# A two-layer graph-attention kernel: the low half of p2 is formed by VectorE from PSUM instead of by GpSimd from SBUF

### Which function is being tuned?

```python
def layer0(h, adj, W_qk, W_v):                       # softmax over the nodes of a weighted row sum
    q, k = split(h @ W_qk.T); v = h @ W_v.T
    w = sum((q @ k.T) / 8 * adj, axis=-1, keepdims=True)
    return softmax(w, axis=1) * v

def layer1(X, A, Wv, bv, aw, ab, Wk, bk):            # graph attention, K = 3 hops
    Xw = X @ Wv + bv
    sj, si = Xw @ aw[:d, 0], Xw @ aw[d:, 0]
    a = A * exp(leaky_relu(sj[:, None, :] + si[:, :, None] + ab[0], 0.2))
    T = a / (sum(a, axis=-1, keepdims=True) + 1e-12)
    H = 0; Xk = X
    for k in range(3):
        H = H + Xk @ Wk[k] + bk[k]
        Xk = T @ Xk
    return relu(H)

x = x + layer0(relu(layernorm(x)), adj, ...)
x = x + layer1(relu(layernorm(x)), adj, ...)
```

### Which lines change?

VectorE subtracts p2_hi from p2 where p2 lies in PSUM, between its second bias addition and emax; GpSimd's subtraction is gone. ScalarE's copy p2s keeps the two logit columns only and no longer waits for the earlier pair's p2_lo. TensorE's two writers of CC, the products for the next p2 and the transpose of wcol, wait for p2_lo instead of p2_hi.

```diff
-    SJ, SI = D, D + 1
+    SJ, SI = 0, 1
...
-        p2s = sb("p2s", [P, G, PS])
+        p2s = sb("p2s", [P, G, PS - D])
...
@@ gpsimd, end of a step
-                if st.has(-3):
-
-                    pool.wait_ge(p2_hi_ready, st.done(-3))
-                    pool.tensor_tensor(out=p2_lo[:, :, :], in0=p2s[:, :, 0:D], in1=p2_hi[:, :, :].bitcast(F32),
-                                       op=ALU.subtract).then_inc(p2_lo_ready, 1)
...
@@ scalar
                     act.wait_ge(p2_done, st.done(-3))
-                    if st.has(-4):
-                        act.wait_ge(p2_lo_ready, st.done(-4))
-                    act.activation(p2s[:, :, :], CC[:, :, 0:PS], ACT.Copy).then_inc(p2_saved, 1)
+                    act.activation(p2s[:, :, :], CC[:, :, D:PS], ACT.Copy).then_inc(p2_saved, 1)
                     act.activation(p2_hi[:, :, :], CC[:, :, 0:D], ACT.Copy).then_inc(p2_hi_ready, 1)
...
@@ vector
                     add_bias(1)
                 if st.has(-3):
 
+                    dve.wait_ge(p2_hi_ready, st.done(-3))
+                    dve.tensor_tensor(out=p2_lo[:, :, :], in0=CC[:, :, 0:D], in1=p2_hi[:, :, :].bitcast(F32),
+                                      op=ALU.subtract).then_inc(p2_lo_ready, 1)
+
                     dve.wait_ge(exps_ready, st.done(-3))
                     dve.tensor_tensor(out=emax[:, :, :], in0=e1[:, :, :], in1=e2[:, :, :],
                                       op=ALU.max).then_inc(emax_ready, 1)
...
@@ tensor, products for the next p2
                     if st.has(-4):
-                        pe.wait_ge(p2_hi_ready, st.done(-4))
+                        pe.wait_ge(p2_lo_ready, st.done(-4))
...
@@ tensor, transpose of wcol
                     if st.has(-3):
-                        pe.wait_ge(p2_hi_ready, st.done(-3))
+                        pe.wait_ge(p2_lo_ready, st.done(-3))
                     pe.wait_ge(w_ready, st.done(0))
                     nc.tensor.transpose(CC[:, 1, 0:N], wcol[:, :], ident[:, :]).then_inc(wt_done, 1)
```

### Where does the old version spend its time?

One profiled execution on the slowest core, in us unless ns is written; L12 is line 12 of the kernel. 1 busy time (PEld: TensorE's weight loads), 2 busy tenths in 40 slices (PEclk: granted clock), 3 DMA queues, 4 the chain that ended last, 5 costly groups with the idle time before them and its releaser, 6 DMA issues.

```text
span 678.2 us, 14673 instructions
## 1 busy us (share of the span) xinstructions
PE 651.0 (96%) x4272; PEld 587.6 (87%) x4272; DVE 597.1 (88%) x2190; ACT 502.2 (74%) x1220; POOL 210.9 (31%) x476
## 2 busy tenths in 40 slices
PE   8799999999999999999999999999999999999886
PEld 7689989989988988988998998898898899899765
DVE  3789998999999999999999999999999999998873
ACT  4578777777777777877877777777777787787662
POOL 3343233223223323313323322322332332332340
PEclk8999999999999999999999999999999999999997
DMA  5222222221222222222222222123222222221101
GB/s 178 63 63 79 77 88 71 78 93 62 77 93 65 74 93 77 66 89 77 76 78 89 65 77 93 62 77 93 66 74 93 77 70 85 80 76 63 48 28 36
DMA packets 54441, 52.02 MB, mean 77 GB/s; under 512 B 3731, under 2 KB 54422, under 8 KB 54422
## 3 DMA queue, kind: packets, MB, share of 16 engines
q1 hardware_dynamic: 54422, 51.79, 24.2%
HBM read 35.00 MB, written 16.78 MB: 76 GB/s over the span
## 4 chain that ended last, share of the span: by engine, by line
PE 52%; DVE 29%; ACT 11%; issue 4%; DMA 1%; SPq 1%; POOL 1%; DVEq 0%; ACTq 0%; POOLq 0%
PE DD L595 14%; DVE emax L537 13%; PE CC L585 9%; PE A L585 7%; ACT e L387 7%; PE A L590 6%; DVE h_lo L560 5%; DVE alpha L544 5%; PE CC L590 5%; PE T L661 4%; PE A L701 4%; ACT e L388 3%; PE A L720 2%; DVE rsum L549 2%; DVE wmax L556 2%
## 5 line engine op out<-in xcount | busy, mean ns | idle before, releaser
L289 POOL TENSOR_TENSOR vareps<-mv,eps_c 128x4 f32<-128x4 f32 x68 | 13.5, 199 | 416.5 <-DVE mv L500 416.5
L585 PE MATMUL DD<-w_hi,h_hi 128*128 128x512 f32 x256 | 106.8, 417 | 0.0
L537 DVE TENSOR_TENSOR emax<-e 128x256 f32<-128x256 f32 x64 | 87.0, 1360 | 16.1 <-ACT e L388 16.1
L585 PE MATMUL DD<-w_lo,h_hi 128*128 128x512 f32 x256 | 100.9, 394 | 0.0
L353 ACT ACTIVATE tnat<-alpha,rinv 128x128 f32<-128x128 f32 x128 | 44.5, 394 | 68.3 <-DVE rinv L552 68.3
L585 PE MATMUL A<-w_hi,h_hi 128*128 128x384 f32 x256 | 92.2, 360 | 0.0
L585 PE MATMUL A<-w_lo,h_hi 128*128 128x384 f32 x256 | 86.7, 339 | 0.0
L370 ACT ACTIVATE qkvs<-A 128x768 f32<-128x768 f32 x64 | 52.0, 812 | 45.4 <-PE A L590 45.4
L590 PE MATMUL DD<-w_hi,h_lo 128*128 128x512 f32 x256 | 80.7, 396 | 0.0
L600 PE MATMUL T<-ident,xn 128*128 128x128 f32 x512 | 77.4, 274 | 1.1 <-ACT xn L397 1.1
L324 POOL TENSOR_TENSOR p_lo<-p2s,p_hi 128x512 fp32r<-128x512 f32 x64 | 76.6, 1196 | 0.0
(11 more groups left out here) (98 smaller groups left out, 1847.8 us busy)
## 6 DMA issues: line engine op xcount, KB each, us to landing
xs<-x_dram SPq DMA_DIRECT2D x64, 256.0 KB, 2.7
adjs<-adj_dram SPq DMA_DIRECT2D x64, 256.0 KB, 2.7
out_dram<-x1s SPq DMA_DIRECT2D x64, 256.0 KB, 2.2
w_f<-w_wk_dram SPq DMA_DIRECT2D x3, 256.0 KB, 4.1
w_f<-wv_t_dram SPq DMA_DIRECT2D x1, 256.0 KB, 3.9
wvt_f<-w1v_t_dram SPq DMA_DIRECT2D x1, 256.0 KB
w_f<-wqk_t_dram SPq DMA_DIRECT2D x1, 128.0 KB, 2.7
aw_f<-w_aw_dram SPq DMA_DIRECT2D x1, 2.0 KB
```

The source lines that it names most:

```text
L537: dve.tensor_tensor(out=emax[:, :, :], in0=e1[:, :, :], in1=e2[:, :, :], op=ALU.max).then_inc(emax_ready, 1)
L585: nc.tensor.matmul(out_, h_hi[:, c, g], w[:, c], start=(c == 0 and n == 0), stop=False)
```

### How long did it take before?

| | |
|---|---|
| time, median of 3 runs (lowest to highest) | 682.06 us (679.57 to 684.75) |
| span of the profiled execution, first to last instruction | 678.2 us |
| PE (TensorE matmul) busy | 651.0 us (96%) |
| DVE (VectorE) busy | 597.1 us (88%) |
| ACT (ScalarE) busy | 502.2 us (74%) |
| POOL (GpSimd) busy | 210.9 us (31%) |
| mean granted TensorE clock | 0.990 of full speed |
| chain that ended last, by engine | PE 52%, DVE 29%, ACT 11%, issue 4% |

### What was predicted before the run?

VectorE's stretch from emax to h_lo and TensorE's own work bound the kernel together. 1.67 - 0.47 = 1.2 us a step, over about 61 steps 73 us, less some 2 us at the end: 682 + 71 = 753 us, between 735 and 768.

### What happened to the run time?

Run time went up by 9.9%.

The changed kernel took 748.91 us (median of 4 runs, 748.44 to 750.45), the kernel before 682.19 us beside it: a ratio of 1.099, 95% interval 1.0957 to 1.1022.

What follows compares the result with a forecast made beforehand.

Steps and rivals of the forecast that it cites:

- new wait: TensorE's wcol transpose, and all later products behind it, wait for VectorE's p2_lo: 1.67 us a step.
- old wait: TensorE's wait for VectorE's h_lo, 0.47 us a step, which VectorE's lighter stretch from emax can take away.
- the forecast's way to a faster time: VectorE passes hb and p2_lo before TensorE reaches the wcol transpose; only h_lo's wait goes, 29 us: 653 us; over 1% faster 0.03.

### Why was the prediction right?

The forecast was 753 us, between 735 and 768; 748.9 us was measured, against 682.2 us for the kernel before. The main cause of the slowdown: TensorE's transpose of the layer-0 row sums writes into the PSUM tile that holds p2, so it now has to wait until VectorE has subtracted p2_lo out of it, and all products that stand behind the transpose in TensorE's program start later. TensorE's weight loads wait there for 93.1 us in 61 steps, 1.53 us each, where they used to wait 26.5 us for VectorE's h_lo; the difference, 66.6 us, is nearly all of the 70.4 us between the two profiled executions (66.7 us between the medians). With the transpose moved behind half of the next block of products, and VectorE's work unchanged, the kernel took 663.0 us, against 679.6 us for the kernel before. The mechanism was as forecast. That the size fits so closely is in part luck: the sum was a new wait less an old one, and both were put too high by about the same.

Point by point:

- *That TensorE waited for h_lo, the low half of layer 0's input with which VectorE's stretch from emax ends, and that this would go.* It did: the list of waits has none of those 26.5 us left.
- *That GpSimd's subtraction held up emax, and emax alone would need about 0.4 us.* It measured 417 ns. That GpSimd was the reason was shown in the old kernel itself: with GpSimd's subtraction cut to 4 columns, emax went from 1360 to 439 ns and the kernel to 658.2 us. In the old trace the subtraction runs from 407.60 to 408.80 and emax, begun at 407.62, ends 0.29 us after it. The Trainium skill (SBUF — State Buffer, "Who interferes with whom") says that a VectorE instruction with two inputs in SBUF contends with a GpSimd instruction that reads SBUF. Of two such instructions, the second one to issue "fully blocks" until the first finishes, says the Trainium skill (SBUF — State Buffer, "Summary: rules for kernel authors"). The trace agrees but for a remainder: emax, the later by 0.02 us, took 1.47 us, 1.05 more than alone, and the two overlap for 1.18 us.
- *That ScalarE's smaller copy would end no wait.* The copy fell from 584 to 155 ns, yet the exponentials still wait for TensorE's transposes, in the changed kernel 0.82 us a step against 0.39. No run had the old copy back in the changed kernel, so its share was read from the trace and not measured by itself.
- *That VectorE can't come to p2_lo earlier, since its chain begins with TensorE's own products of the same step.* It began 0.04 us after them (406.04 to 406.08) and ran with no idle time shown to the end of p2_lo. With p2_lo moved ahead of x1 (the layer-0 result) and of the second bias addition in VectorE's order, the wait fell to 0.41 us and the kernel to 680.4 us: the loss is set by what stands ahead of p2_lo in that order.
- *The size: 1.67 us of new wait less 0.47 us of old wait, 1.2 us a step.* The new wait measured 1.53 us. Most of the 0.14 us too much is the time that p2_lo adds behind the bias addition, taken as the 0.69 us of an instruction of the same form: it took 0.68 us, but it started 0.08 us before the recorded end of the addition, so it moved the end of the chain by 0.60 us. The rest is 0.02 us from p2_lo's end to the transpose (0.05 instead of 0.07), and 0.03 us by which the old transpose's load had started before the recorded end of the load ahead of it. The old wait was worth less than its record: with GpSimd's subtraction cut to 4 columns it was gone, and a step took 9.70 us against 10.04, 0.34 us less and not 0.47. From that 9.70, the step of the changed kernel (11.21) is 1.51 us longer and the old one 0.34, so the net is 1.17 us against the 1.2 forecast: the two errors, 0.16 and 0.13 us, cancel. For the same reason the forecast's way to a faster time, 653 us with only the old wait gone, was too low: the kernel with the small subtraction took 658.2 us.

So the two effects are apart: with the new wait almost hidden (a step of 9.81 us) the move is a gain of 2.4%, and with it a loss of 9.9%.

### What carries over to other kernels?

Whoever moves a reader of a PSUM tile to another engine also moves the moment at which the tile comes free: look for the next writer of that tile, see when it stands in its engine's order, and add up what the new reader has to do before it comes to the read. A small instruction (here one transpose) at the head of a long block of products makes the whole block wait for its semaphore; putting it where the semaphore will have been raised, or nearly so, turned 749 us into 663 here. And an elementwise instruction that takes several times as long as another of its shape is worth a look at what GpSimd does at the same moment.

### What did the runs show of the hardware that was not expected?

When the old kernel's transpose had to wait 2.27 us for GpSimd's subtraction in each step, the kernel took 871.5 us (one run), and the granted TensorE clock averaged 0.901 of full speed over the execution, against 0.990 without that wait and 0.991 in the changed kernel with its waits of 1.53 us. In one such step, in the windows view (stretch in us, length, busy us and count of PE, PEld, VectorE, ScalarE and GpSimd, then granted clock, DMA share, GB/s):

```profile
404.40:406.60 2.20, 0.21 (x2) 0.00 (x0) 2.01 (x4) 2.20 (x7) 2.03 (x4) 1.00 0.17 28
406.60:408.00 1.40, 1.36 (x4) 1.17 (x5) 1.19 (x8) 0.31 (x2) 0.00 (x0) 0.56 0.42 143
408.00:410.00 2.00, 2.00 (x6) 1.52 (x6) 1.36 (x4) 0.65 (x2) 0.00 (x0) 0.50 0.44 131
410.00:412.00 2.00, 2.00 (x13) 1.70 (x12) 0.00 (x0) 0.20 (x1) 0.00 (x0) 0.96 0.37 131
```

TensorE has next to nothing to do from 404.40 to 406.60; right after, the granted clock averages 0.56 and then stands at 0.50, its lower level of 1.2 GHz, until about 410, and TensorE's products of 512 columns, 0.23 us apart in the changed kernel, were up to 0.43 us apart behind another such wait. Of 60 steps, 12 kept the clock and took 11.94 to 11.98 us; 48 lost it and took 13.43 to 13.54 us. The drop costs about 1.54 us on top of the wait itself, 74 us in all. Why it comes behind most of the waits and not behind others of the same length wasn't tried.
